# The first attention layer of an eight-layer kernel: scores in three float32r products, squares summed on ScalarE, head norm placed in other steps

### What is the reference?

```python
q = jnp.einsum('bim,mhd->bhid', x, wq)
k = jnp.einsum('bim,mhd->bhid', x, wk)
q = _rmsnorm(q); k = _rmsnorm(k)        # x / sqrt(mean(x*x) + 1e-6), over the head's 128
q = _rope(q); k = _rope(k)
...                                     # causal softmax of q k^T / 128, times v, times wo
```

### What does the change do?

The copies of the turned q and k on ScalarE now write float32r (the high part). VectorE subtracts them from the same PSUM tile and writes the low part. A score is three products: high with high, high keys with low queries, low keys with high queries. ScalarE squares each tile of 128 columns by itself in steps 1 to 4, with the sum as a second output, and VectorE's reduction is gone. The sums have two buffers. VectorE's parts of the next unit stand in steps 0 to 3, and only rope's product with the cosine of the unit after next is left in step 7.

```diff
--- before.py
+++ after.py
@@ -294,6 +294,10 @@
 
 
             dve_step.done(dve, nc.vector.tensor_scalar(v, src, scale, eps, ALU.mult, ALU.add))
+            root_of(dve, dst, v)
+
+        def root_of(dve, dst, v):
+
             dve_step.done(dve, nc.vector.tensor_scalar(dst.bitcast(I32), v.bitcast(I32), -0.5, float(0x5F3759DF),
                                                        ALU.mult, ALU.add))
             half_v = half[:, 0:dst.shape[1]]
@@ -693,11 +697,14 @@
             rot = big_a[:].rearrange("p (b t k c) -> p b t k c", b=B, t=TB, k=2)
             swap = big_b[:, 0:2 * T].rearrange("p (t k c) -> p t k c", t=TB, k=2)
             square = big_b[:, 2 * T:4 * T].rearrange("p (t k c) -> p t k c", t=TB, k=2)
+            q_high, k_high = over("a0_q_high", "q_ch", 0, [P, B, T]), over("a0_k_high", "k_ch", 0, [P, B, T])
+            q_low, k_low = over("a0_q_low", "x_tok", 0, [P, B, T]), over("a0_k_low", "big_c", 4 * T, [P, B, T])
             prob_sum = nrm[:].rearrange("p (b t) c -> p b (t c)", b=B)
             cos = nrm_ch[:, 0:T].rearrange("p (t c) -> p t c", t=TB)
             sin = nrm_ch[:, T:2 * T].rearrange("p (t c) -> p t c", t=TB)
             wqkv, wo = wide_w, out_w
-            mean_sq, root_v = var_eps[:, 0:2 * TB], var_eps[:, 2 * TB:4 * TB]
+            mean_sq = [var_eps[:, b * 2 * TB:(b + 1) * 2 * TB] for b in range(B)]
+            root_v = rstd[:, 2 * TB:4 * TB]
             rms = rstd[:, 0:2 * TB].rearrange("p (t k) -> p t k", k=2)
             k_scale = half[:, 8 * TB:12 * TB].rearrange("p (u t) -> p u t", u=UNITS)
             rec_sum = stats[:].rearrange("p t n -> p (t n)")
@@ -709,6 +716,7 @@
             squared, summed = Rises(sem("a0_squared"), UNITS), Rises(sem("a0_summed"), UNITS)
             rotated = Rises(sem("a0_rotated"), UNITS)
             q_turned = Rises(sem("a0_q_turned"), UNITS * 4)
+            high_copied = Rises(sem("a0_high_copied"), UNITS * 4)
             t_copied = Rises(sem("a0_t_copied"), UNITS * 4)
             scored = going_on("attention_scored", TURNS, UNITS * TB)
             exp_done = going_on("attention_exp_done", TURNS, UNITS * TB)
@@ -737,7 +745,7 @@
 
                     wait(pe, p_copied, t, u * TB + i)
                     if i == 0:
-                        wait(pe, t_copied, t, (u - 1) * 4)
+                        wait(pe, t_copied, t, (u - 1) * 4 - 1)
                     nc.tensor.matmul(project_bank[:, 0:3 * D], x_ch[:, tile * P:(tile + 1) * P],
                                      wqkv[:, bass.ds((t * 2 + u // 2) * (3 * D), 3 * D)], start=True, stop=True
                                      ).then_inc(projected.sem, 1)
@@ -770,8 +778,11 @@
                     wait(pe, exp_done, turn, u * TB + k - 1)
                     for a, z in chunks(k * P, T):
                         own = a == k * P
-                        ins = nc.tensor.matmul(dst[:, a:z], k_ch[:, b, k * P:(k + 1) * P], q_ch[:, b, a:z],
-                                               start=True, stop=not own)
+                        keys = slice(k * P, (k + 1) * P)
+                        nc.tensor.matmul(dst[:, a:z], k_high[:, b, keys], q_high[:, b, a:z], start=True, stop=False)
+                        nc.tensor.matmul(dst[:, a:z], k_high[:, b, keys], q_low[:, b, a:z], start=False, stop=False)
+                        ins = nc.tensor.matmul(dst[:, a:z], k_low[:, b, keys], q_high[:, b, a:z], start=False,
+                                               stop=not own)
                         if own:
                             ins = nc.tensor.matmul(dst[:, a:a + P], ident_b, mask_kq, start=False, stop=True)
                     ins.then_inc(scored.sem, 1)
@@ -847,15 +858,20 @@
                     nc.scalar.copy(qk[:, u % 2, i], project_bank[:, 0:2 * D].rearrange("p (k c) -> p k c", k=2))
                     nc.scalar.copy(v[u][:, i, :], project_bank[:, 2 * D:3 * D]).then_inc(p_copied.sem, 1)
 
-                def squares(t, u):
-                    act.wait_ge(p_copied.sem, p_copied.here(t, (u + 1) * TB))
-                    wait(act, summed, t, u)
-                    nc.scalar.activation(square, qk[:, u % 2], ACT.Square).then_inc(squared.sem, 1)
+                def squares(t, u, i):
+                    act.wait_ge(p_copied.sem, p_copied.here(t, u * TB + i + 1))
+                    if i == 0:
+                        wait(act, summed, t, u - 1)
+                    for x in range(2):
+                        ins = nc.scalar.activation(square[:, i, x, :], qk[:, u % 2, i, x, :], ACT.Square,
+                                                   accum_out=mean_sq[u % 2][:, 2 * i + x:2 * i + x + 1])
+                    if i == TB - 1:
+                        ins.then_inc(squared.sem, 1)
 
                 def copy_in(t, u, q):
                     act.wait_ge(q_turned.sem, q_turned.here(t, u * 4 + q + 1))
-                    dst = (q_ch, k_ch)[q // 2]
-                    nc.scalar.copy(dst[:, u % 2, (q % 2) * CH:(q % 2 + 1) * CH], m(q)).then_inc(t_copied.sem, 1)
+                    dst = (q_high, k_high)[q // 2]
+                    nc.scalar.copy(dst[:, u % 2, (q % 2) * CH:(q % 2 + 1) * CH], m(q)).then_inc(high_copied.sem, 1)
 
                 def copy_out(t, u):
                     act.wait_ge(pv_done.sem, pv_done.here(t, (u + 1) * TB))
@@ -882,8 +898,9 @@
                             if k == 0 and not (first and u == 0):
                                 sums.copy(act, *earlier)
                                 copy_out(*earlier)
-                            if PROJECT * k == TB and not (last and u >= 2):
-                                squares(*later)
+                            if 1 <= k <= TB // PROJECT and not (last and u >= 2):
+                                for i in range(PROJECT * (k - 1), PROJECT * k):
+                                    squares(*later, i)
                     if last:
                         copy_out(turn, UNITS - 1)
                         sums.copy(act, turn, UNITS - 1)
@@ -891,7 +908,8 @@
                 for u in range(2):
                     for i in range(TB):
                         take(0, u, i)
-                    squares(0, u)
+                    for i in range(TB):
+                        squares(0, u, i)
                 for q in range(4):
                     copy_in(0, 0, q)
                 each_turn(act, body, TURNS)
@@ -899,18 +917,21 @@
             def vector(dve):
                 every, halves = (P, TB, 2, D), (P, TB, 2, D // 2)
 
-                def sum_squares(t, u):
+                def take_low(t, u, q):
+                    dve.wait_ge(high_copied.sem, high_copied.here(t, u * 4 + q + 1))
+                    part = slice((q % 2) * CH, (q % 2 + 1) * CH)
+                    high, low = ((q_high, q_low), (k_high, k_low))[q // 2]
+                    split_low(low[:, u % 2, part], m(q), high[:, u % 2, part]).then_inc(t_copied.sem, 1)
+
+                def by_cos(t, u):
                     dve.wait_ge(squared.sem, squared.here(t, u + 1))
-                    nc.vector.tensor_reduce(mean_sq.rearrange("p (t k) -> p t k", k=2), square, AX.X, ALU.add
-                                            ).then_inc(summed.sem, 1)
-
-                def by_cos(t, u):
                     wait(dve, q_turned, t, (u - 1) * 4)
                     nc.vector.tensor_tensor(rot[:, u % 2], qk[:, u % 2], cos.unsqueeze(2).broadcast_to(every), ALU.mult)
 
                 def roots(t, u):
+                    nc.vector.tensor_scalar(root_v, mean_sq[u % 2], 1.0 / D, RMS_EPS, ALU.mult, ALU.add).then_inc(summed.sem, 1)
                     dve.wait_ge(summed.sem, summed.here(t, u + 1))
-                    inverse_root(dve, rms.rearrange("p t k -> p (t k)"), mean_sq, root_v, 1.0 / D, RMS_EPS)
+                    root_of(dve, rms.rearrange("p t k -> p (t k)"), root_v)
 
                 def upper_by_sin(t, u):
                     nc.vector.tensor_tensor(swap[:, :, :, 0:D // 2], qk[:, u % 2, :, :, D // 2:D],
@@ -931,8 +952,7 @@
                     nc.vector.tensor_tensor(of_q, of_q, rms[:, :, 0:1].broadcast_to((P, TB, D)), ALU.mult
                                             ).then_inc(rotated.sem, 1)
 
-                early = (sum_squares, by_cos, upper_by_sin, roots)
-                late = (lower_by_sin, rotate, norm_q)
+                late = ((upper_by_sin, lower_by_sin), (rotate,), (roots,), (norm_q,))
 
                 def add_up(turn, u, k):
 
@@ -962,13 +982,16 @@
                         for k in range(TB):
                             if k == 1 and not (first and u == 0):
                                 sums.invert(dve, *earlier, rec_sum[:, 0:TB])
+                            if k >= TURN_STEP and not (last and u == UNITS - 1):
+                                take_low(*following, k - TURN_STEP)
                             add_up(turn, u, k)
                             if k < len(late) and not (last and u == UNITS - 1):
-                                late[k](*following)
```

(19 more changed lines are left out.)

### Where does the old version spend its time?

One profiled execution on the slowest core, in us unless ns is written; L12 is line 12 of the kernel. 1 busy time (PEld: TensorE's weight loads), 2 busy tenths in 40 slices (PEclk: granted clock), 3 DMA queues, 4 the chain that ended last, 5 costly groups with the idle time before them and its releaser, 6 DMA issues.

```text
span 2314.7 us, 31110 instructions
## 1 busy us (share of the span) xinstructions
PE 1923.7 (83%) x10159; PEld 1101.8 (48%) x10159; DVE 1392.9 (60%) x3031; ACT 1225.2 (53%) x1822; POOL 201.5 (9%) x209
## 2 busy tenths in 40 slices
PE   6999999947499999999469999849928999934893
PEld 2555555536355555555222222238814555534773
DVE  3777777651667776667584442143476666676665
ACT  3555565513365566655349999723335555533451
POOL 0000000013000000000000000044400000003432
PEclk9999999968799999999779999959959999966997
DMA  9300000021100000000100000032110000020311
GB/s 227 2 1 1 1 0 0 1 93 50 55 13 22 21 21 12 18 21 19 28 1 1 1 0 1 1 118 71 48 35 8 13 20 10 19 93 21 88 42 52
DMA packets 87173, 72.19 MB, mean 31 GB/s; under 512 B 29184, under 2 KB 76048, under 8 KB 86800
## 3 DMA queue, kind: packets, MB, share of 16 engines
q1 hardware_dynamic: 80912, 57.94, 10.1%
q0 software_dynamic: 6144, 12.76, 1.7%
HBM read 47.81 MB, written 22.67 MB: 30 GB/s over the span
## 4 chain that ended last, share of the span: by engine, by line
PE 60%; issue 13%; DVE 13%; POOL 6%; ACT 5%; DMA 2%; SPq 0%; ACTq 0%; DVEq 0%; POOLq 0%
PE ot L1233 10%; PE s L1216 6%; PE s L773 5%; PE ot L784 5%; PE s L1218 5%; PE ot L3022 5%; PE s L3047 4%; PE mm L741 4%; POOL f_rows L2197 3%; POOL sp_outs L2204 3%; PE mm L1256 2%; ACT probs L3100 2%; DVE stats L310 1%; PE mm L761 1%; PE mm L796 1%
## 5 line engine op out<-in xcount | busy, mean ns | idle before, releaser
L1335 ACT ACTIVATE probs<-s,zeros 128x1024 f32<-128x1024 f32 (+4 forms) x384 | 343.7, 918 | 304.6 <-PE s L1218 192.1
L1412 DVE TENSOR_TENSOR big_c<-big_c,probs 128x1024 f32<-128x1024 f32 (+4 forms) x288 | 249.8, 896 | 82.1 <-ACT probs L1335 80.6
L1233 PE MATMUL ot<-probs,big_c 128*64 128x512 f32 (+3 forms) x1280 | 296.6, 576 | 0.0
L3100 ACT ACTIVATE probs<-s,zeros 128x1024 f32<-128x1024 f32 x256 | 267.0, 1112 | 34.4 <-PE s L3047 32.7
L1216 PE MATMUL s<-a1d_q_rows,a1d_k_high 128*128 128x512 f32 (+3 forms) x384 | 157.9, 412 | 8.2 <-DVE a1d_x_lo L1023 8.2
L773 PE MATMUL s<-q_ch,k_ch 128*128 128x512 f32 (+3 forms) x384 | 154.9, 503 | 0.0
L878 ACT ACTIVATE probs<-s,zeros,half 128x1024 f32<-128x1024 f32 (+7 forms) x128 | 106.6, 833 | 88.5 <-PE s L773 79.4
L3047 PE MATMUL s<-q_ch,k_ch 64*128 64x512 bf16 x512 | 142.4, 386 | 9.0 <-ACT probs L3100 7.1
L784 PE MATMUL ot<-probs 128*128 128x512 f32 (+3 forms) x384 | 148.6, 496 | 0.1
L1218 PE MATMUL s<-a1d_q_rows,a1d_k_low 128*128 128x512 f32 (+3 forms) x384 | 143.1, 373 | 0.0
L3022 PE MATMUL ot<-probs,wide_w 128*32 128x512 f32 x1024 | 137.4, 610 | 1.1 <-ACT probs L3100 0.4
(11 more groups left out here) (366 smaller groups left out, 3580.6 us busy)
## 6 DMA issues: line engine op xcount, KB each, us to landing
out_w<-rec_dram SPq DMA_DIRECT2D x48, 256.0 KB, 3.8
f_w_raw<-in_f_w SPq DMA_DIRECT2D x16, 512.0 KB, 6.9
f_rows<-zero_row SPq DMA_DIRECT2D x4, 1518.0 KB, 15.8
f_rows_in<-f_rows SPq DMA_DIRECT2D x12, 396.0 KB, 4.7
f_raw<-in_f_w SPq DMA_DIRECT2D x8, 514.0 KB, 7.8
f_rows_in<-f_rows SPq DMA_DIRECT2D x8, 330.0 KB, 5.8
nrm<-sp_outs SPq DMA_DIRECT2D x4, 512.0 KB, 5.1
nrm_ch<-sp_outs SPq DMA_DIRECT2D x4, 512.0 KB, 4.7
```

The lines of the kernel that those rows point to most:

```text
L1233: ins = nc.tensor.matmul(ot[h * DK:(h + 1) * DK, a:z], v[:, b, k, 0 if shared else h, :], probs[:, (2 * k + h) % RING, a:z], start=(k == 0 ...
L1335: nc.scalar.activation(probs[:, i % RING, low:T], s[h][:, low:T], ACT.Exp, bias=zeros[:], scale=scale).then_inc(exp_done.sem, 1)
L1412: nc.vector.tensor_tensor(part, part, probs[:, i % RING, low_of(k):T], ALU.add).then_inc(summed.sem, 1)
L3100: nc.scalar.activation(probs[:, (k % 2) * G2 + h, :], s[i % 2][:], ACT.Exp, bias=zeros[:], scale=D2 ** -0.5).then_inc(exp_done.sem, 1)
```

### How long did it take before?

| | before |
|---|---|
| median of 3 runs | 2317.22 us (2316.61 to 2318.05) |
| the profiled execution | 2316.57 us, span 2314.7 us |
| mean granted TensorE clock | 0.913 |
| first attention layer | about 19 to 482 us of the span |
| 100 to 200 us: TensorE busy, granted clock | 98.96 us, 1.00 |
| the same: VectorE, ScalarE busy | 73.87 us, 58.51 us |
| from one unit to the next (249.68 to 276.45 us) | 26.8 us |
| VectorE's sum over the squares (L904), 16 times | 2286 ns each |
| VectorE's running sum over 512 columns (L945), 16 times | 692 ns each |

### Did it help?

Change in run time: -0.5%.

The changed kernel takes 2305.80 us (median of 5 runs, 2304.16 to 2306.58) against 2317.22 us before (now also 5 runs, 2314.13 to 2318.81): a ratio of 0.995, 95% interval 0.9939 to 0.9961. That is 11.4 us less, inside the predicted range and 2.2 us under the predicted 2308.

A forecast was written before the change was run, and what follows sets the result against it. TensorE was taken to bound the changed stage. Scores -22 us, ScalarE's squares +6 and the start +8 sum to -8 us: 2309 us, with 2308 as the likeliest case, range 2295 to 2321.

The forecast's parts named there:

- The direction and the cause: First attention layer, 16 units: TensorE bounds it, cheaper score products shorten each unit; faster by over 0.2%, chance 0.62.
- The term of the scores: Scores of each unit: three float32r products take 6.2 us instead of 7.7 in float32; 1.4 us a unit, 22 us saved.
- The charge for ScalarE in the middle: Long steps of each unit: tile-wise squares at 0.3 to 0.5 us delay exponentials; 0.4 us a unit, 6 us added.
- The way to the other side: Long steps: if a square with its sum costs over 0.55 us, ScalarE delays them; about 2325 us; slower given 0.15.
- The charge for the start: Layer start: squares add 3 to 6 us for each of two units, low halves about 1; 8 us added.
- The place of VectorE's work: Each unit: VectorE loses a 2.29 us reduction, gains four subtractions of about 0.7 us, and stays off the path.

### Why was the prediction right, and which of its terms were off?

**The direction and the cause: right.** The forecast was that TensorE bounds the stage, a layer cut into 16 units of work, and that three cheaper float32r products in place of one float32 product shorten every unit. The main cause of the outcome is TensorE's time for the scores. With float32 scores put back and all the rest of the change kept, the kernel took 2320.6 us against 2305.8, so the scores with their low halves are worth 14.7 us, more than the whole measured gain of 11.4 us. In the middle of the layer a unit fell from 26.48 to 25.33 us by them. They give this only beside the rest of the change; with the cheaper scores alone the kernel was slower, as told below.

**The term of the scores: too large.** The forecast took 7.7 us a unit for the float32 scores and 6.2 us for the three products, both from the time of one piece of 512 columns, and came to 1.4 us a unit, 22 us. Measured are 1.15 us a unit. Both of its sums were too small: in the chain of waits the float32 scores of a unit take 8.15 us and the three products 6.9. The piece after a bf16 mask takes 0.05 to 0.06 us more in both kernels (0.92 for 0.86 us in float32, 0.29 for 0.23 in the first float32r product), and the first piece of a unit's second step about 0.2 us more. Where the new scores are the dearer ones are the pieces of 128 columns, 0.28 for 0.22 us. What is left is 1.25 us a unit, and 0.08 us of it goes to the eight mask products, 0.07 for 0.06 us each. The Trainium skill, FP8 and Floating Point Precision, TensorE Precision Notes, says that a true FP32 matmul makes four passes through the array. The trace is near it for long pieces: 0.86 us for 512 columns, 3.7 times the 0.23 us of one float32r product.

**The charge for ScalarE in the middle: not there.** The forecast put 0.3 to 0.5 us on a square with its sum and charged 0.4 us a unit, 6 us in all, for late exponentials. A square with its sum takes 0.29 us, and the exponential of a long step starts 0.04 us after its scores. With float32 scores put back and the squares kept tile by tile, a unit took 26.48 us against 26.75 before, so the rest of the change costs nothing there and gives 0.27 us. There is no loss, but only just: with every square of the loop done twice, so 0.58 us a tile, a unit took 28.3 us and the kernel 2349.5 us. The Trainium skill, ScalarE: Activation LUTs, What ACT_TABLE_LOAD costs, gives 186 ns plus 0.833 ns a column for an instruction with immediate scale and bias, an estimate of 293 ns for 128 columns. The trace is near it: 308 ns for a square's row on average. That one square follows the other every 292 ns is another matter: the square's row, then the row of 198 ns that reads its sum, each starting about 0.1 us before the one ahead of it ends.

**The way to the other side: right in kind, less than half in size.** The forecast said that over 0.55 us for a square with its sum ScalarE would hold back each long step and bring about 2325 us, 19 us above the changed kernel. At 0.58 us the kernel took 2349.5 us, 44 us above it, with the start as it was. Three waits of TensorE recur in a unit: for the copy of a step's first projection (0.3 and 0.4 us in two steps), for VectorE's last part of q (0.4 us), and, the longest, 1.3 us for an exponential in a short step, which queues behind the last squares. They sum to 2.4 of the 3.0 us that a unit lost.

**The charge for the start: near.** The forecast was 8 us for the squares and the first low halves, and 5.6 us were measured. The squares of two units cost about 5.5 us (with one instruction for each of the two units the kernel took 2300.7 us, and the start came 5.4 us earlier), where 3 to 6 us for each unit were forecast; the low halves cost 2.1 us and not 1, and one shortened wait gave 1.7 back.

**A term that was missing.** The diff also lets a unit's first projection go after three of the four pieces of the turned q and k (in the changed kernel, after the third low half). The forecast passed over that line. In the kernel before, this one wait shortened alone gave 4.2 us (2312.8 us): 1.7 at the start and 0.17 us in each unit.

**The place of VectorE's work: a bystander by the forecast, a condition by the runs.** The forecast said that VectorE stays off the path, which is true of the change as it is made. With the scores and that wait alone changed, VectorE's reduction and its other parts stood in the short steps together with the low halves, and the kernel took 2356.9 us: 40 us slower than before, though TensorE had the same three products. TensorE waited 0.95 and 1.8 us a unit for low halves, and after most of these waits the granted clock fell to 0.50 for over 3 us, which is an estimated 17 of the 40 us. With the squares by tile and without the reduction, but with the old order of the parts, it took 2313.6 us. So the order is worth 7.8 us, and the reduction, its single square and their one buffer of sums together 43 us; these were not taken apart. The end pays a little: in the last interval between units, where no projections fill the long steps, the chain of waits goes through VectorE, and the interval lasts 23.4 us against 21.3 with the old order.

That the sum came out near is in part luck. In the profiled executions the start cost 5.6 us (forecast 8), the sixteen units gave 18.6 (forecast 22 - 6 = 16), and the layers behind gave 0.6 back, 12.4 us of span in all. Inside the units the errors cancelled in part: the scores gave less than forecast and the last interval lost, while the charge on ScalarE did not come and the shortened wait, which nobody had counted, helped.

### What carries over to other kernels?

Before moving a step off a full engine, write down for each step of the schedule what the helper engines already do there. The same three cheaper products made this kernel 0.5% faster with VectorE's reduction gone and its work in the long steps, 0.1% faster with the reduction gone and the work in the short steps, and 1.7% slower with the reduction kept there as well. An engine that is busy for 77 to 80 us of 100, as ScalarE was with doubled squares, can be full in the steps that count: compare new work with the idle time ahead of the one instruction that others wait for. And read every changed wait in a diff as a term of its own; here a "- 1" was worth 4.2 us.

### What did the runs show that was not expected?

- An activation with a sum has two rows in the trace, 308 and 198 ns, and yet one activation with its sum follows the other every 0.29 us, as the rows overlap by about 0.1 us each; adding up both rows would give 0.5 us.
- The granted clock can fall in a stage that is still nearly full. With the scores and one wait alone changed it was 0.95 to 0.97 over three stretches of 100 us, where TensorE was busy for 88 to 91 us and in each unit stood idle for 0.95 us and then for 1.8 to 1.9 us before the next unit's first projection. It fell to 0.50 after ten of thirteen such pairs of waits and not after the other three. With the doubled squares TensorE was busy for 91 to 92 us, waited 1.3 to 1.4 us once in a unit and under 0.7 us otherwise, and the clock stayed at 1.00 over the same three stretches.
- The changed kernel has one gap that no wait explains: at 265.55 us of its span ScalarE stood for 2.1 us at "issue", at the border of two turns of the loop, and that interval was 25.97 us instead of 25.33. The run with float32 scores and the one with doubled squares have longer intervals there too, the kernel before has none, and neither has the run with the start's squares in one instruction each (25.47 us), whose loop is the same. The profile counts 60 packets on queue 14 (instructions), 61 and 64 in those two runs, 52 before and 55 in the run without the gap; whether that is the cause is open.
